# Attention with a float16 pair product in five slots of six, and one low part of six on VectorE

**Profiler page.** One profiled execution on the slowest core, in us unless ns is written; L12 is line 12 of the kernel. 1 busy time (PEld: TensorE's weight loads), 2 busy tenths in 40 slices (PEclk: granted clock), 3 DMA queues, 4 the chain that ended last, 5 costly groups with the idle time before them and its releaser, 6 DMA issues.

```text
span 2955.5 us, 65153 instructions
## 1 busy us (share of the span) xinstructions
PE 2748.9 (93%) x21913; PEld 1753.7 (59%) x21936; DVE 1802.2 (61%) x2920; ACT 1497.5 (51%) x2830; POOL 1393.7 (47%) x846
## 2 busy tenths in 40 slices
PE   4899999999979999999999999999999999996785
PEld 1344444444424876777777778678677677773232
DVE  6633333333368876876877778678678677782543
ACT  4422222222302666666676666666666666764332
POOL 1000000000012776776777677677677677775443
PEclk9999999999966999999999999999999999998888
DMA  7211001100140112021121121120111211203443
GB/s 270 75 58 57 21 36 57 57 28 28 57 86 9 28 50 53 25 53 50 26 57 30 44 59 31 45 53 27 51 47 28 57 31 43 64 19 104 146 126 115
DMA packets 144873, 170.09 MB, mean 58 GB/s; under 512 B 75980, under 2 KB 93900, under 8 KB 144540
## 3 DMA queue, kind: packets, MB, share of 16 engines
q1 hardware_dynamic: 139628, 152.99, 17.8%
q10 hardware_dynamic: 4912, 12.87, 1.4%
HBM read 89.94 MB, written 75.76 MB: 56 GB/s over the span
## 4 chain that ended last, share of the span: by engine, by line
PE 58%; issue 5%; DVE 3%; POOL 3%; DMA 1%; ACT 1%; SPq 0%; POOLq 0%; ACTq 0%
PE out_ps L1016 15%; PE scores L975 14%; PE search L829 14%; PE out_ps L1004 10%; DVE row_max L851 3%; POOL probs_low L930 2%; PE search L836 2%; PE search L1062 1%; PE search L841 1%; POOL parts L951 1%; PE scores L980 1%; PE out_ps L998 1%; DMA parts<-inverse_scratch 0%; ACT probs L1166 0%; DVE v_parts L1111 0%
## 5 line engine op out<-in xcount | busy, mean ns | idle before, releaser
L930 POOL TENSOR_TENSOR probs_low<-probs 128x1024 f16<-128x1024 f32 (+2 forms) x768 | 1296.4, 1703 | 605.0 <-ACT probs L1166 540.2
L1166 ACT ACTIVATE probs<-scores 128x512 f32<-128x512 f32 (+3 forms) x2304 | 1173.7, 561 | 717.7 <-PE scores L975 476.2
L851 DVE TENSOR_REDUCE row_max<-search 128x1 f32<-128x512 f32 (+1 forms) x1983 | 1193.9, 651 | 370.2 <-PE search L829 362.3
L975 PE MATMUL scores<-q_sb,k_sb 97*64 97x512 f16 (+3 forms) x4608 | 1056.6, 366 | 61.1 <-ACT probs L1166 39.3
L829 PE MATMUL search<-k_sb,q_sb 96*64 96x512 f16 (+1 forms) x3966 | 905.6, 376 | 18.2 <-POOL v_parts L915 12.9
L975 PEld LDWEIGHTS scores<-q_sb,k_sb 97*64 97x64 f16 x4608 | 431.4, 110 | 250.6 <-ACT probs L1166 81.0
L1016 PE MATMUL out_ps<-probs,v_parts 128*64 128x512 bf16 (+3 forms) x3072 | 560.3, 365 | 0.0
L829 PEld LDWEIGHTS search<-k_sb,q_sb 96*64 96x64 f16 x3966 | 386.5, 111 | 142.8 <-DVE row_max L851 35.5
L1004 PE MATMUL out_ps<-probs,v_sb 128*64 128x512 f32 (+1 forms) x1536 | 462.2, 593 | 0.0
L1016 PE MATMUL out_ps<-probs_low,v_parts 128*64 128x512 f16 (+3 forms) x1536 | 394.6, 354 | 0.0
L909 POOL MEMSET k_sb<- 1x4096 f16 x2 | 7.0, 3507 | 739.4 <-POOLq L51 739.3
(11 more groups left out here) (134 smaller groups left out, 1843.9 us busy)
## 6 DMA issues: line engine op xcount, KB each, us to landing
out_scratch<-out_sb SPq DMA_DIRECT2D x120, 256.0 KB
qk_scratch<-qk_part SPq DMA_DIRECT2D x128, 128.0 KB, 2.0
v_scratch<-v_rows SPq DMA_DIRECT2D x32, 512.0 KB, 2.6
v_sb<-v_scratch SPq DMA_DIRECT2D x16, 1024.0 KB, 11.1
parts<-out_scratch SPq DMA_DIRECT2D x32, 512.0 KB
k_sb<-qk_scratch SPq DMA_DIRECT2D x96, 128.0 KB, 2.6
q_sb<-qk_scratch SPq DMA_DIRECT2D x48, 224.0 KB, 3.9
x_sb<-in_x SPq DMA_DIRECT2D x8, 1024.0 KB, 14.3
```

What stands on the lines that cost most here:

```text
L851: ins = nc.vector.reduce_max(row_max[:, rows[0], j // CHUNK_BLOCKS:j // CHUNK_BLOCKS + 1], bank[:, 0:blocks * P], AX.X)
L930: nc.gpsimd.tensor_tensor(probs_low[:, buf, 0:width], probs[:, n % NP_BUF, 0:width], probs_high[:, n % NP_BUF, 0:width, 1], ALU.subtract)\
L975: mm = nc.tensor.matmul(bank[h:h + 2 * D, 0:width], k_sb[s][0:ROWS + 1, j * P + h:j * P + h + 2 * D], q_sb[s][0:ROWS + 1, i * QT + q0:(i + ...
L1166: nc.scalar.activation(probs[:, n % NP_BUF, col:col + width], scores[m % BANKS][:, 0:width], ACT.Exp, scale=EXP_SCALE).then_inc(exp_done, 1)
```

**Starting point.**

| | before |
|---|---|
| median of 3 runs | 2956.17 us (2950.15 to 2957.05) |
| profiled execution | 2957.36 us, span 2955.5 us, granted TensorE clock 0.961 |
| TensorE busy | 2748.9 us (93%) |
| VectorE busy | 1802.2 us (61%) |
| ScalarE busy | 1497.5 us (51%) |
| GpSimd busy | 1393.7 us (47%) |
| `row_max` (line 851) on VectorE | 1983 instructions, mean 651 ns |
| `probs_low` (line 930) on GpSimd | 768 instructions, mean 1703 ns |

**Reference program.**

```python
xn = _layernorm(x, axis=-1)
x = x + attention(xn) + ffn(xn)
# attention: H = 16 heads, T = 4096, D = 32 features a head
scores = jnp.einsum('bhqd,bhkd->bhqk', Q, K) / jnp.sqrt(D)
scores = jnp.where(causal, scores, -jnp.inf)
probs = jax.nn.softmax(scores, axis=-1)
out = jnp.einsum('bhqk,bhkd->bhqd', probs, V)
return jnp.einsum('btc,oc->bto', out, W_proj)
```

**Patch.** Slots whose number is not a multiple of six now take the product in parts; before, it was those that are not a multiple of three. In the slots that are 3 modulo 6 VectorE makes the low part, ahead of the row maxima of that slot; GpSimd makes it in the slots 1, 2, 4 and 5 modulo 6, as before. The four buffers of `probs_low` now come round after four or five slots instead of six, and the wait on `pv_done` follows that.

```diff
--- before.py
+++ after.py
@@ -647,9 +647,13 @@
 CHUNKS = max_chunks()
 NPAIR = len(PAIRS)
 NIT = 2 * NPAIR
-in_halves = lambda n: n % 3 != 0
+in_halves = lambda n: n % 6 != 0
+split_by_vector = lambda n: n % 6 == 3
+vector_splits_before = lambda n: sum(1 for m in range(n) if split_by_vector(m))
 splits_before = lambda n: sum(1 for m in range(n) if in_halves(m))
-NSPLIT = splits_before(NIT)
+reuse_distance = lambda n: n - max(m for m in range(n - NP_BUF, n) if sum(map(in_halves, range(m, n))) == NL_BUF)
+NVECTOR = vector_splits_before(NIT)
+NSPLIT = splits_before(NIT) - NVECTOR
 NCHUNK = len(CHUNKS)
 
 EARLY_Q = T - QT
@@ -773,6 +777,7 @@
         scores_ready = sem("scores_ready")
         exp_done = sem("exp_done")
         low_done = sem("low_done")
+        vector_low_done = sem("vector_low_done")
         v_high = sem("v_high")
         v_split = sem("v_split")
         pv_done = sem("pv_done")
@@ -925,7 +930,7 @@
             def low_part(it, n):
 
                 pool.wait_ge(exp_done, it * (2 * NIT) + (2 * n + 2))
-                pool.wait_ge(pv_done, it * NIT + (n + 1))
+                pool.wait_ge(pv_done, it * NIT + (n + 1 + NP_BUF - reuse_distance(n)))
                 width, buf = width_of(n), splits_before(n) % NL_BUF
                 nc.gpsimd.tensor_tensor(probs_low[:, buf, 0:width], probs[:, n % NP_BUF, 0:width],
                                         probs_high[:, n % NP_BUF, 0:width, 1], ALU.subtract)\
@@ -934,17 +939,17 @@
             split_v(0, 1)
             with pool.Fori(0, LAST_IT) as it:
                 for n in range(NIT):
-                    if in_halves(n):
+                    if in_halves(n) and not split_by_vector(n):
                         low_part(it, n)
                     if n % NPAIR == CONVERT_SLOT + 2:
                         split_v(1 - n // NPAIR, it * 2 + (n // NPAIR + 2))
             for n in range(NPAIR):
-                if in_halves(n):
+                if in_halves(n) and not split_by_vector(n):
                     low_part(LAST_IT, n)
                 if n == CONVERT_SLOT + 2:
                     split_v(1, LAST_IT * 2 + 2)
             for slot in range(TAIL):
-                if slot < NPAIR and in_halves(NPAIR + slot):
+                if slot < NPAIR and in_halves(NPAIR + slot) and not split_by_vector(NPAIR + slot):
                     low_part(LAST_IT, NPAIR + slot)
                 for u in units_in(slot + 1):
                     pool.wait_ge(parts_in[u % RING], 32 * (u // RING + 1))
@@ -1008,7 +1013,11 @@
 
                     for part, at in ((0, 0), (0, 2 * D), (1, 0)):
                         if part == 1:
-                            pe.wait_ge(low_done, it * NSPLIT + (splits_before(n) + 1))
+                            if split_by_vector(n):
+                                pe.wait_ge(vector_low_done, it * NVECTOR + (vector_splits_before(n) + 1))
+                            else:
+                                pe.wait_ge(low_done, it * NSPLIT
+                                           + (splits_before(n) - vector_splits_before(n) + 1))
                         for x in (1, 0):
                             j, q0, col, width, _ = steps[x]
                             rhs = (probs_low[:, splits_before(n) % NL_BUF, col:col + width] if part
@@ -1091,7 +1100,18 @@
             nc.vector.tensor_scalar(shift[:, :], search[0][0:NB, 0:P], -1.0, LIFT, ALU.mult, ALU.add)\
                 .then_inc(shift_ready, 1)
 
+            def low_part(it, n):
+
+                dve.wait_ge(exp_done, it * (2 * NIT) + (2 * n + 2))
+                dve.wait_ge(pv_done, it * NIT + (n + 1 + NP_BUF - reuse_distance(n)))
+                width, buf = width_of(n), splits_before(n) % NL_BUF
+                nc.vector.tensor_tensor(probs_low[:, buf, 0:width], probs[:, n % NP_BUF, 0:width],
+                                        probs_high[:, n % NP_BUF, 0:width, 1], ALU.subtract)\
+                    .then_inc(vector_low_done, 1)
+
             def slot(it, n, last=False):
+                if split_by_vector(n):
+                    low_part(it, n)
                 head, k = divmod(n, NPAIR)
                 base = None if last and head == 1 else search_base(it, head)
                 work = list(chunks_at(k)) if base else []
```

**Effect.** The kernel now needs 1.6% more time.

| | before | after |
|---|---|---|
| median of 4 runs | 2953.57 us | 2999.66 us (2997.29 to 3001.31) |
| ratio to before | | 1.0155, 95% interval [1.0138, 1.0173] |
| profiled execution | 2957.36 us | 2997.29 us, span 2995.4 us, clock 0.961 |

The kernel became 46 us slower; the forecast was 13 to 15 us slower (2969 us).

A forecast was written before the change was run, and what follows sets the result against it. TensorE was taken to bound the kernel. Per round 0.3 us lost against 0.19 gained, in 165 search rounds, made plus 18 us; some 5 us back elsewhere left plus 13: 2969 us, range 2922 to 3012.

The forecast's parts named there:

- TensorE bounds the stretch: From 1420 to 1660 us of the profile before, TensorE is busy 235.67 of 240 us, VectorE 177.91.
- the pair saves 0.19 us in each of 192 slots, 36 us: A product as a float16 pair takes 0.67 us, in float32 0.86; 36 us off the path over 192 slots.
- the 5 us that were to come back where there is no search: Slots without a search were to give back some 5 us against the plus 18 us of 165 rounds.
- VectorE's low part takes 1.25 to 1.4 us by itself and 1.6 us beside GpSimd: VectorE's subtraction of 1024 columns: 1.25 to 1.4 us estimated, with another 0.3 us expected for turns with GpSimd.
- The extra work fills VectorE to about 98% where there is a search: In the 63 of 72 slots with maxima, VectorE, over 80% busy already, goes to about 98%.
- TensorE then waits 0.3 us in each of 165 rounds with a search, 50 us in all: VectorE frees none of three search banks for 1.6 us; the fourth block after comes some 0.3 us too soon.
- The strongest way to the other side: VectorE starts when GpSimd has just finished, 1.25 us fit its slack: all 36 us won, 2921 us; chance of faster 0.36.

**Why the forecast had the right sign and too small a size.**

**TensorE bounds the stretch, and the pair saves 0.19 us in each of 192 slots, 36 us.** Right. With VectorE's subtraction left out, the kernel took 2919.6 us against 2953.8 before: 34 us. Of the 5 us that were to come back where there is no search, 4 are seen: the last head, which has none, took 230.1 us against 234.1 before.

**VectorE's low part takes 1.25 to 1.4 us by itself and 1.6 us beside GpSimd.** Nearly right on average, and not in each round: 1.51 us is the mean in the changed kernel, but the median is 1.22 us and single ones reached 2.33 us, so there was a turn in some rounds (slots 3, 27, 45 and 69 of a head above all) and none in half of them (slots 9, 15, 21, 51, 57 and 63, with 1.21 us). With GpSimd's subtractions for `probs_low` left out it was 1.22 us, except once a head. The two engines take turns, as the forecast had it: in one head GpSimd's subtraction ended at 1808.64 us, and VectorE's, begun at 1807.68, ended at 1809.72, 1.08 us behind it, where it takes 1.21 us alone. This agrees with the Trainium skill, SBUF — State Buffer, section "Who interferes with whom": a VectorE instruction with two inputs in SBUF contends with a GpSimd instruction that reads SBUF, and the one that comes second is blocked until the first has finished. The same section has `tensor_reduce` never contending on this chip, and that agrees too: `row_max` took 646 ns on average in the changed kernel and 651 ns before.

**The extra work fills VectorE to about 98% where there is a search.** Too high: from the end of slot 3's exponential to that of slot 66's it was busy 80% before and 90% after, mean over 13 heads.

**TensorE then waits 0.3 us in each of 165 rounds with a search, 50 us in all.** This is the step that failed, by its size: the cost was 80 us (2999.7 against 2919.6 us), 0.49 us a round by the same count. Since only a difference was left, 50 less some 36 against 80 less 34, an error of 30 us in one term made 46 us out of 13.

That TensorE would wait for a bank was right. The 0.3 us for it came with no row or working behind it, and one value stood for all rounds. The time that each round of six slots takes, from the end of the exponential of its first slot to that of the next round's first slot, mean over 13 heads, in us, worked out from the traces:

| slots of the head | 0-5 | 6-11 | 12-17 | 18-23 | 24-29 | 30-35 | 36-41 | 42-47 | 48-53 | 54-59 | 60-65 | 66-71 |
|---|---|---|---|---|---|---|---|---|---|---|---|---|
| changed | 11.25 | 10.01 | 9.60 | 9.84 | 10.62 | 9.47 | 10.54 | 10.06 | 9.75 | 9.53 | 9.97 | 7.82 |
| VectorE's part left out | 10.90 | 9.06 | 9.10 | 9.72 | 9.48 | 9.14 | 10.22 | 9.13 | 9.75 | 9.34 | 9.79 | 7.69 |
| difference | 0.35 | 0.95 | 0.50 | 0.12 | 1.14 | 0.33 | 0.32 | 0.93 | 0.00 | 0.19 | 0.18 | 0.13 |

Three rounds of twelve (6-11, 24-29, 42-47) make 3.0 of the 5.1 us a head, and one costs nothing. In the round at slot 24, VectorE was still 0.87 us behind with maxima when the exponential was ready, and its subtraction then took 2.04 us, so that it ended 2.9 us after the exponential; TensorE stood still for 0.90 us. Neither the lag nor the length alone tells the dear rounds: in the slots 57 and 63 VectorE was 0.86 and 0.99 us late as well, with 1.21 us of subtraction, and their rounds cost 0.19 and 0.18 us, while slot 9, 0.26 us late with the same 1.21 us, cost 0.95. Leaving out what GpSimd subtracts for `probs_low` took 0.82 us from the round at slot 24, 0.41 from that at slot 42 and nothing from that at slot 6. What else makes just these rounds the dear ones (the search blocks that happen to lie there is one guess) stays open.

**The main cause.** VectorE works through the search's maxima and the low part in one order, and while it makes a low part it empties none of the three search banks. TensorE, with nothing to spare, then waits for a bank: its weight loads waited 119.1 us for `row_max` between 1000 and 2600 us, against 6.2 us before, and no row there has it wait for a low part. That this costs 80 us is shown by leaving VectorE's part out (2919.6 us). How it divides is shown in part. With GpSimd's subtractions for `probs_low` left out the kernel took 2969.1 us, 31 us less; but some 12 us of that are the last head, without a search, which is shorter in every run without them (218.2 against 230.1 us here). In the fifteen heads with a search the cost falls from 79 to 64 us. And one turn came anew in that run, behind the low part of V that GpSimd makes once a head: its round became 0.81 us longer, 12 us in all. So turns with GpSimd are worth some 28 us, and 51 us are what a full-width low part of 1.2 us costs by itself, an estimate from these figures. In slot 27 of one head the turn was seen to go over whole: the low part fell from 2.04 to 1.22 us and the wait for the bank from 1.06 to 0.24 us.

Half the columns, 0.68 us where nothing disturbed it, and none of GpSimd's, cost only 12 us in the fifteen heads, and nothing in ten rounds of twelve (0.06 us at most). Beyond that the slack is used up: a second piece of the same length in the next slot cost 38 us more, and one piece of the full length 52 us more. The gain shrinks as well: beside VectorE's subtraction the float16 pair is worth 20 us (3020.1 against 2999.7 us), not 34.

**The strongest way to the other side**, 1.25 us hidden in the slack and 2921 us, did not come about: even without GpSimd's subtractions, 1.22 us did not fit into the slack (2969.1 us). The run with half the columns and none of GpSimd's took 2921.1 us, but that the two numbers are the same is chance: it paid 12 us in the heads with a search and gained 12 us in the last head.

**Rivals.** That the four buffers of the low part come round sooner was not the cause: with VectorE's part left out the rotation is the same and the whole gain is there, though GpSimd waits 112 us for products. Whether it shifts GpSimd's work into VectorE's turn was not tried by itself. That VectorE is simply full does not hold either: it is busy 84% of the stretch from 1420 to 1660 us, and less work in one piece cost more than more work in two (2969.1 against 2955.1 us). Nor did the low part hold up maxima by waiting for the exponential: before it VectorE stood idle only in the slots 3 and 69 of a head, outside the search. A low part behind the maxima of its slot instead of ahead of them, and a fourth search bank, were not tried.

**What to carry to other kernels.**

Spare time of an engine is worth only as much as fits between two of its deadlines: here VectorE was idle a quarter of the time, and 0.68 us in each round of six slots cost nothing in ten rounds of twelve, while the 1.5 us of the change cost 0.48 us a round with a search on average. Before work is moved, look at the longest time for which the receiving engine may stop serving the bounding one, in every round of a period and not in one: the same change cost 0.00 us in one round and 1.14 in another. Leaving work out to find its price can move other work into a new collision, so compare round by round. When the gain of a move and its cost are nearly equal, run each of them alone: the 34 us and the 80 us were both plain, and their difference was not.

**What the runs showed of the hardware.**

Cutting an instruction in two can make the work take longer in all. The Trainium skill, Perfetto Trace Analysis, section "Optimizing Scalar/DVE Operations", says that breaking up instructions may let work be completed sooner when VectorE is not saturated but makes other engines wait. With GpSimd's subtractions left out this trace agrees: two pieces of 719 ns gave 2955.1 us, one of 1281 ns 2969.1 us. With them it went the other way: two pieces of 1234 ns gave 3079.4 us, one of 1509 ns 2999.7 us, because the second piece came beside a GpSimd subtraction (1.56 us on average, and 0.91 us for the first). The turn-taking slows both sides: GpSimd's subtraction rose from a mean of 1703 to 1753 ns by the change, and its longest from 2.35 to 2.87 us.
